# The same kernel with its SBUF tensors placed on multiples of 512 and 1024 bytes

### What does this kernel compute?

```python
def _L1_attn_ref(e_s, Wqk, Wvk):          # 16 heads
    qe = jnp.einsum('bsd,hed->bhse', e_s, Wqk)
    scores = jnp.einsum('bqd,bhkd->bhqk', e_s, qe)
    ak = jax.nn.softmax(scores, axis=2)
    ws = jnp.einsum('bhqk,bkd->bhqd', ak, e_s)
    hk = jnp.einsum('bhqd,hod->bhqo', ws, Wvk)
    ...
def _L1_ffn_ref(x, w1, b1, w2, b2, router_w, router_b, w_down, w_up):
    orig_out = jax.nn.gelu(x @ w1 + b1, approximate=False) @ w2 + b2
    ...
    up = jnp.einsum('ter,erd->ted', act, w_up) * SCALING
    moe_out = jnp.einsum('ted,te->td', up, comb_w)
    return orig_out + moe_out.reshape(orig_shape)
h = _L0_tok_ref(x, ...)
h = h + _L0_attn_ref(_layernorm(h), ...)
h = h + _L0_ffn_ref(_layernorm(h), ...)
h = h + _L1_attn_ref(_layernorm(h), ...)
h = h + _L1_ffn_ref(_layernorm(h), ...)
```

### Which lines change?

Sizes and addresses in the code are in words of 4 bytes. `LEFT` and `RIGHT` are the first word that the kernel's tensors can take and the word behind the last. Pieces of a region of 32 words or more now start on a multiple of 32 words from the region's start. `keep` is lengthened so that `turned` starts on a multiple of 128 words; `router_rows` so that the tensors of `attend` that follow it start on a multiple of 256; `forward_free` so that those of `feed_forward` do. On the right side a filler tensor and rows of `wz` lengthened from 3264 to 3328 words place `wz`, `wz_a`, `wz_b` and `wz_low` on multiples of 256 words. The instructions are the same, on other addresses.

```diff
--- before.py
+++ after.py
@@ -84,6 +84,15 @@
         yield t, t % unroll, t // unroll
 
 
+LINE = 32
+LEFT, RIGHT = 4128, 57336
+
+
+def up_to(words, multiple):
+
+    return -(-words // multiple) * multiple
+
+
 class Region:
 
 
@@ -98,6 +107,8 @@
 
     def take(self, *shape):
         n = int(np.prod(shape))
+        if n >= LINE:
+            self.at = up_to(self.at, LINE)
         assert self.at + n <= self.size, (self.at, n, self.size)
         v = self.tensor[:, self.at:self.at + n]
         self.at += n
@@ -126,7 +137,8 @@
         k.bank = [ctx.enter_context(nc.psum_tensor(f"bank{i}", [P, 512], F32)) for i in range(8)]
 
 
-        keep = region("keep", 10316 + TILES + EXPERTS - SEQS * RD + SEQS * EXPERTS)
+        KEEP = 10316 + 2 * LINE + TILES + EXPERTS - SEQS * RD + SEQS * EXPERTS
+        keep = region("keep", up_to(LEFT + KEEP, 128) - LEFT)
         k.HL = keep.take(SEQS, DL)
         k.H = k.HL[:, :, 0:D]
         k.w1 = keep.take(2, F0)
@@ -145,7 +157,8 @@
         k.half_neg = keep.take(1)
         k.eps = keep.take(1)
 
-        k.turned = region("turned", 2 * SEQS * (S + 1))
+        TURNED = 2 * SEQS * (S + 1)
+        k.turned = region("turned", TURNED)
 
         k.sorted_x = nc.dram_tensor("sorted_x", (SLOTS, D), F32, kind="Internal").ap()
         k.sorted_y = nc.dram_tensor("sorted_y", (TILES * P, D), F32, kind="Internal").ap()
@@ -172,13 +185,16 @@
                 fold_trace(nc, k, A)
                 attend_linear(nc, k, A)
             both = ctx.enter_context(ExitStack())
-            k.wz = both.enter_context(nc.sbuf_tensor("wz_high_and_b", [P, 2, WZ], F32R, side="right"))
-            k.raw_a = both.enter_context(nc.sbuf_tensor("wz_a", [P, WZ], F32, side="right"))
-            with nc.sbuf_tensor("wz_b", [P, WZ], F32, side="right") as k.raw_b:
-                pass
-            k.wz_low = both.enter_context(nc.sbuf_tensor("wz_low", [P, WZ], F32R, side="right"))
+            both.enter_context(nc.sbuf_tensor("right_edge", [P, RIGHT % 256], F32, side="right"))
+            WZP = up_to(WZ, 256)
+            k.wz = both.enter_context(nc.sbuf_tensor("wz_high_and_b", [P, 2, WZP], F32R, side="right"))[:, :, 0:WZ]
+            k.raw_a = both.enter_context(nc.sbuf_tensor("wz_a", [P, WZP], F32, side="right"))
+            with nc.sbuf_tensor("wz_b", [P, WZP], F32, side="right") as raw_b:
+                k.raw_b = raw_b[:, 0:WZ]
+            k.wz_low = both.enter_context(nc.sbuf_tensor("wz_low", [P, WZP], F32R, side="right"))[:, 0:WZ]
             experts(nc, k, A)
-        k.rd = region("router_rows", SEQS * RD).take(SEQS, RD)
+        at = up_to(LEFT + keep.size, LINE // 4) + TURNED
+        k.rd = region("router_rows", up_to(at + SEQS * RD, 256) - at).take(SEQS, RD)
         attend(nc, k, A, both)
         both.close()
         feed_forward(nc, k, out)
@@ -882,7 +898,7 @@
                     sp.dma_start(xr[:, j, :], k.sorted_x[here, :]).then_inc(x_dma[j], 16)
                 if isinstance(t, int) and t == 2:
 
-                    sp.dma_start(k.raw_a[:, :], A["wz"][0:DA]).then_inc(k.wz_in, 16)
+                    sp.dma_start(k.raw_a[:, 0:WZ], A["wz"][0:DA]).then_inc(k.wz_in, 16)
                     sp.dma_start(k.raw_b[0:DB, :], A["wz"][DA:D]).then_inc(k.wz_in, 16)
                     sp.dma_start(k.raw_b[DB:P, :], A["wz"][DA:D]).then_inc(k.wz_in, 16)
 
@@ -891,13 +907,13 @@
 
 
             pool.wait_ge(k.wz_in, 48)
-            pool.tensor_copy(k.wz[:, 0, :], k.raw_a[:, :]).then_inc(split, 1)
+            pool.tensor_copy(k.wz[:, 0, :], k.raw_a[:, 0:WZ]).then_inc(split, 1)
             pool.tensor_copy(k.wz[:, 1, :], k.raw_b[:, :]).then_inc(split, 1)
             pool.wait_ge(split, 2)
             pool.tensor_tensor(k.wz[DB:P, 1, :], k.raw_b[DB:P, :], k.wz[DB:P, 1, :], ALU.subtract
                                ).then_inc(split, 1)
             pool.wait_ge(split, 3)
-            pool.tensor_tensor(k.wz_low[:, :], k.raw_a[:, :], k.wz[:, 0, :], ALU.subtract).then_inc(split, 1)
+            pool.tensor_tensor(k.wz_low[:, :], k.raw_a[:, 0:WZ], k.wz[:, 0, :], ALU.subtract).then_inc(split, 1)
 
         @block.tensor
         def _(pe):
@@ -1375,7 +1391,7 @@
 def feed_forward(nc, k, out):
 
     H, bank, sem = k.H, k.bank, k.sem
-    w = Region(k.ctx.enter_context(nc.sbuf_tensor("forward_free", [P, 7600], F32)), 7600)
+    w = Region(k.ctx.enter_context(nc.sbuf_tensor("forward_free", [P, 7936], F32)), 7936)
     ht, ob = w.take(FC, GT), w.take(GS, D)
     al = w.take(SEQS, LOW * RANK + 1)
     al4 = w.take(GS, LOW * RANK + 1)
```

### What does the profiler show before the change?

How to read it: one execution, slowest core, us unless ns; L and a number is a source line. 1 busy time by engine, 2 the same in 40 slices (tenths; PEclk the granted TensorE clock), 3 DMA queues, 4 the chain that set the end, 5 groups by cost and what they waited for, 6 DMA issues and landing times. The chain is left out here.

```text
span 1059.0 us, 24653 instructions
## 1 busy us (share of the span) xinstructions
PE 976.4 (92%) x7410; PEld 888.0 (84%) x7411; DVE 642.0 (61%) x1725; ACT 598.3 (56%) x2089; POOL 222.3 (21%) x407
## 2 busy tenths in 40 slices
PE   7989999179999996899999999999999999679998
PEld 6879888179999996788788888888989898469997
DVE  3835666532111111677878778778788776577765
ACT  2534444233434341576877777777777777575552
POOL 6513556542000001426111111111111110200000
PEclk9999999588999999899999999999999999879999
DMA  7778001351111110102000000000000000000001
GB/s 191 211 259 248 22 26 61 94 145 35 41 41 41 41 37 30 35 20 58 2 2 0 0 0 0 0 0 0 0 0 0 0 1 2 1 1 31 31 23 38
DMA packets 37373, 46.70 MB, mean 44 GB/s; under 512 B 5220, under 2 KB 33086, under 8 KB 36546
## 3 DMA queue, kind: packets, MB, share of 16 engines
q1 hardware_dynamic: 25362, 31.27, 9.7%
q0 software_dynamic: 4608, 9.44, 3.2%
q10 hardware_dynamic: 7344, 5.25, 1.6%
HBM read 28.11 MB, written 14.75 MB: 40 GB/s over the span
## 5 line engine op out<-in xcount | busy, mean ns | idle before, releaser
L1202 ACT ACTIVATE wz_a<-bank,attend_free 128x128 f32<-128x128 f32 x512 | 181.4, 367 | 112.2 <-DVE attend_free L1326 110.7
L1326 DVE TENSOR_REDUCE attend_free<-bank 128x4 f32<-128x512 f32 x128 | 88.0, 689 | 48.5 <-PE bank L1120 44.5
L1130 PE MATMUL bank<-tokens_turned,wz_high_and_b 128*128 128x256 f32 x384 | 108.3, 282 | 0.9 <-DVE tokens_turned L1365 0.9
L1132 PE MATMUL bank<-tokens_turned,wz_low 128*128 128x256 f32 x384 | 108.6, 283 | 0.0
L1131 PE MATMUL bank<-tokens_turned,wz_high_and_b 128*128 128x256 f32 x384 | 108.0, 281 | 0.0
L1133 PE MATMUL bank<-tokens_turned,wz_high_and_b 128*128 128x256 f32 x384 | 107.6, 280 | 0.0
L1134 PE MATMUL bank<-tokens_turned,wz_high_and_b 128*128 128x256 f32 x384 | 107.1, 279 | 0.0
L945 ACT ACTIVATE turned<-bank 128x384 f32<-128x384 f32 x78 | 37.4, 491 | 119.6 <-PE bank L916 119.6
L1202 ACT ACTIVATION_READ_ACCUMULATOR wz_a<-bank,attend_free 128x1 f32 x512 | 104.5, 204 | 0.0
L915 PE MATMUL bank<-turned 128*128 128x128 f32 x468 | 93.7, 282 | 8.2 <-issue 5.0
L916 PE MATMUL bank<-turned 65*128 65x128 f32 x468 | 93.1, 281 | 0.0
(11 more groups left out here) (313 smaller groups left out, 2689.1 us busy)
## 6 DMA issues: line engine op xcount, KB each, us to landing
wide<-in_w_e SPq DMA_DIRECT2D x4, 1152.0 KB
sorted_x<-wide SPq DMA_DIRECT2D x1, 3744.0 KB, 13.3
turned<-sorted_x SPq DMA_DIRECT2D x39, 96.0 KB, 1.9
sorted_y<-turned ACTq DMA_DIRECT2D x39, 96.0 KB, 1.6
wide<-in_w_e SPq DMA_DIRECT2D x4, 768.0 KB
out<-forward_free SPq DMA_DIRECT2D x32, 96.0 KB, 1.6
keep<-rows SPq DMA_DIRECT2D x16, 189.0 KB
wz_a<-in_wz SPq DMA_DIRECT2D x1, 1632.0 KB, 7.6
```

The source lines that it names most:

```text
L1130: pe.matmul(o, wz[:, 0, m], src[:, AH, :], start=True, stop=False)
L1132: pe.matmul(o, wz_low[:, m], src[:, AH, :], start=False, stop=False)
L1202: ins = act.activation(probs[:, par, a, :], bank[i][:, S * p:S * (p + 1)], ACT.Exp, bias=neg[:, par, a:a + 1], accum_out=sums[:, par, a:a ...
L1326: dve.tensor_reduce(neg[:, par, HP * odd:HP * (odd + 1)], bank[odd][:, :].rearrange("p (a b) -> p a b", a=HP), X, ALU.max, negate=True).th ...
```

### How fast was the old version?

| | |
|---|---|
| median of three runs | 1065.84 us (1060.69 to 1068.26) |
| profiled execution, its own time | 1060.84 us |
| its span in the trace | 1059.0 us |
| granted TensorE clock, mean of the span | 0.966 |
| TensorE busy | 976.4 us, 92% of the span, 7410 matmuls |
| VectorE busy | 642.0 us, 61% |
| ScalarE busy | 598.3 us, 56% |
| GpSimd busy | 222.3 us, 21% |
| DMA | 46.70 MB, 44 GB/s over the span |

### What was predicted before the run?

TensorE's back-to-back matmuls were taken to bound the kernel; 4.3 us from the feed-forward and 9.0 us from the projections made a likeliest gain of 13 us, from 1066 to 1053 us, range 1030 to 1068 us.

### What happened to the run time?

Change in run time: +0.32%.

The changed kernel takes 1066.75 us (median of 22 executions) against 1062.10 us for the kernel before on the same chips: ratio 1.0032, 95% interval 1.0018 to 1.0046. The kernel got slower, where 13 us faster were forecast: the medians differ by 4.65 us, and the ratio stands for 3.4 us, 1.9 to 4.9 by its interval. The profiled spans are 1064.0 us after and 1059.0 us before.

What follows compares the result with a forecast made beforehand.

Steps and rivals of the forecast that it cites:

- the end moves with the spacing of matmuls: TensorE, busy for all 340 us from 540 to 880 us: only the distance between matmuls can move the kernel's end.
- a worse place costs 4%: 512-column matmuls: 237 ns in the feed-forward's first product, 64 bytes off, against 228 ns for scores; 9 ns or 4%.
- the projections gain 4%, 9 us: 1920 projections to z, weights 96 bytes off a multiple of 128: 4.7 ns saved on each, 9.0 us.
- the feed-forward gains 4%, 4.3 us: Feed-forward: 240 matmuls of the first product save 9 ns each and 192 pairs 11 ns each, 4.3 us.
- the scores stay: 640 score matmuls, already on multiples of 128 bytes, counted as unchanged; a second 4% there and elsewhere would add about 15 us.
- the 9 ns might have nothing to do with addresses: Rival: the 9 ns may come from neighbours on other engines; time stays at 1066 us; within 1% had 0.42.
- The doubt that only some 6 ns of a projection are open to change: Projections: 256 more columns cost 111 ns, so only 6 ns of 117 is not in proportion to columns.
- The strongest way to a slower end: Expert stage, tokens moved 256 bytes past a 512 multiple: 780 matmuls losing 20 ns each, 1081 us; slower by over 1%: 0.06.

### Why was the prediction wrong?

**The cause of the outcome.** The change makes the 1920 projections of the second attention slower: 119.8 ns from start to start on average where it was 117.3, 3593 instead of 3520 ns for the 30 of a step, and 4.7 us over the 64 steps (227.6 to 232.3 us). The medians of the two kernels differ by 4.65 us, and 1.9 to 4.9 us is what the interval of their ratio allows. Not the distance to a multiple of 512 matters, but the place of the weights relative to the tokens that are streamed: before, the weights `wz` lay 96 bytes past the tokens, modulo 128 (the remainder after whole steps of 128 bytes); the change puts both on multiples of 128, so that the difference is 0. With the difference put back to 96 and the tokens left where the change puts them, the kernel took 1061.49 us (all three weight tensors 96 bytes past a multiple of 512, 3520 ns for the 30 projections); with weights and tokens both 384 bytes past a multiple of 512, hence off it but with a difference of 0, it took 1067.22 us (3587 ns for the 30).

**That the end moves with the spacing of matmuls: right.** From 540 to 880 us TensorE is busy all the time at the granted clock of 1.00, the 2.4 GHz level, before and after; it gets 2928 matmuls done before and 2903 after. `attend` took 498.0 us from its first to its last matmul before and 502.3 after, and that is most of the 5.0 us between the two traces.

**That a worse place costs 4%: wrong, and this is the step that failed.** The prediction set two matmuls of 512 columns side by side, 228 ns for the scores and 237 ns for the feed-forward's first product 64 bytes off a multiple of 128, and read the 9 ns as the price of the place. The 237 came from three distances behind the pairs of another product, at the start of a group of 30. In ns they are 235, 233 and 236 before, and after the change, where the operands lie on multiples of 512, they are 235, 233 and 236 again; later in the group both kernels have mostly 226 or 227. So the 9 ns belong to the point of the group at which they were read, and moving both operands of this product from 64 bytes past a multiple of 128 to a multiple of 512 cost or gained nothing.

**That the projections gain 4%, 9 us: wrong in sign.** They lost 2%, 4.7 us. The prediction looked at each tensor's own start and never at the difference of the two that one stretch of TensorE's work reads at the same time. That the two are read at the same time is in the trace; the timeline after, PE being matmuls and PEld weight loads:

```profile
705.07 0.28 PE L1146 MATMUL bank<-tokens_turned,wz_high_and_b 128*128 128x256 f32 x1
705.07 0.19 PEld L1147 LDWEIGHTS bank<-tokens_turned,wz_high_and_b 128*128 128x128 f32 x1
...
705.19 0.28 PE L1147 MATMUL bank<-tokens_turned,wz_high_and_b 128*128 128x256 f32 x1
705.19 0.19 PEld L1148 LDWEIGHTS bank<-tokens_turned,wz_low 128*128 128x128 f32 x1
```

The next weights begin to load in the same 10 ns in which the tokens begin to stream. That the two reads get in each other's way when their places agree modulo 128 bytes is a guess; the runs show the dependence on the difference, not the mechanism. The Trainium skill, "TensorE: Matmul & The Clock Gate", section "Step-by-step: what each phase is for", says that TensorE reads the streamed operand and the weights through independent ports and that loading the next weights takes no read bandwidth from the running matmul. That alone would leave the spacing the same at every relative place of the two operands; here the same instructions take 117.3 or 119.8 ns on average by it, and the measurement decides. By the Trainium skill, "TensorE: Matmul & The Clock Gate", section "Back-to-back issue gap", a lone 256-column matmul at the full clock would be about 109 ns from the next, an estimate from its formula; the 117 to 120 ns measured here are above that.

**That the feed-forward gains 4%, 4.3 us, and that the scores stay: nothing came in either.** The pairs of the feed-forward take 1.71 us for six in both kernels, and its 512-column matmuls have the distances given above. All score matmuls together: 151.7 us before, 151.8 after. This fits the cause above: weights and streamed operand of these products were moved by the same amount and had a difference of 0 modulo 128 bytes before and after.

**The counter-arguments.** That the 9 ns might have nothing to do with addresses was right, though the neighbours on other engines were not shown to be the reason. The doubt that only some 6 ns of a projection are open to change was borne out in size, as the two places differ by 2.4 ns; that nothing would then happen was not. The strongest way to a slower end was seen in the wrong place: the expert stage, whose turned tokens moved off a multiple of 512, took 204.2 us before and 203.9 after (936 of its matmuls read these tokens, not 780 as the sum had it). The slower end came from the very matmuls that were to gain.

**Range and chances.** The measured time lies within the range of 1030 to 1068 us and within 1% of the time before, to which 0.42 was given. No step of the sum led there: the range reached above the time before, and the effect is small.

**What stays open.** Only differences of 96 and 0 bytes modulo 128 were run; 32 and 64 were not, so that 64 in place of 128 bytes as the period would fit all eight kernels as well. The difference isn't all that counts. With the weights alone put back (480, 224 and 480 bytes ahead of the tokens, modulo 512), the 30 projections of a step mostly took 3504 to 3510 or 3536 to 3539 ns, not 3520; with the tokens alone put back (128 bytes modulo 512) they mostly took 3556 to 3559 or 3596 to 3604, not 3593. And the score matmuls took 151.7 to 151.8 us before, after and in three of the experiments, but 153.0 with the weights alone put back, where neither of their operands had moved from the places of the changed kernel, and 153.5 and 153.2 in the two kernels with the tokens put back, where tokens and z are 128 bytes apart modulo 512. So what runs ahead of a matmul, or the remainder modulo 512, has a part too, and no run tells which. Nor does every pair of operands show the effect: the 160 matmuls in `attend` that load tokens as weights and stream 192 columns of `wz` had their difference changed from 96 to 0 as well, and all of them together took 19.7 us before and after.

### What carries over to other kernels?

A row that is to show the price of one property has to be taken from places that differ in nothing else: compare whole groups over a settled stretch, or the same matmul at the same point of its group, not three neighbours. Where TensorE runs without a gap, look at pairs: the operand that streams and the weights that load beside it; aligning both to the same round number gave the projections here the worse of the two relative places tried. A change of addresses alone is worth some tenths of a per cent here, so it is judged by the spacing in the trace rather than by a few times.

### What did the runs show of the hardware?

The distance between fp32r matmuls of 256 columns with a fresh load of weights before each depends on the starts of weights and streamed operand through their difference: 3520 ns for 30 of them (median) in three kernels at a difference of 96 bytes modulo 128 and 3509 in a fourth, 3587 to 3596 ns in four kernels at 0. The pattern over the five matmuls of a group repeats to the nanosecond (118, 117, 120, 117, 115) when the difference is kept and both places are changed. Matmuls of 192 columns with the two operands in each other's place showed no such dependence (19.7 us for 160 at 96 and at 0). Moving both operands of the feed-forward's 512-column product by the same amount, from 64 bytes past a multiple of 128 to a multiple of 512, left its distances as they were, to the nanosecond (235, 233 and 236 ns at the start of a group).
